# A perceiver layer with shared and routed experts on one core: the engines' order laid out anew from the last attention to the first slot

## The edit

1. **The list from the last attention on** (`plan()`, from tile 3) is written anew. `unit` and `lead` are gone. In their place there are three steps for each unit: `hid` (hidden product, TensorE), `feat` (GELU and the two parts, ScalarE and VectorE) and `down` (TensorE), each with its own place. The remainder `xl` and the copy of the routing sums (`rz`) have places of their own too.
2. **Units run expert by expert.** `unit_at` now gives expert n // 16 and half (n // 8) % 2: units 8 to 15 already need all four tiles, and the splits of the second expert are needed only from unit 16 on.
3. **Bias rows later.** SyncE loads `rows` after the transposed context of tile 1. VectorE copies the matmul's result into `mix` without them and adds them in `bias_folds`, before it adds `mix` to x. The last, short part of a context tile gets a semaphore of its own, waited for before the last block of `W`.
4. **The norm's output is added to x on GpSimd**, after the eight scatters, no longer by VectorE in each `norm3`; the final adds wait for it (`x3_ready`).
5. `lsum2` has two columns, so that the second softmax of a tile can run before the first one's sum is used.

The core of the diff; of the order's two lists a few lines stand for all:

```diff
-        order += [("S", t + 1, 0), ("S", t + 1, 1), *having(c, "xn2T"), *having(late, "xn3T"),
+        order += [("S", t + 1, 0), ("S", t + 1, 1), *having(c, "xn2T"), *having(late, "xn3T", "xl"),
...
-              ("proj", c), ("norm3", late), ("norm2", c), ("split", 0), ("W", t, 0, 3), ("split", 1),
-              ("xn2T", c), ("xn3T", late), ("W", t, 3, 6), ("split", 2), ("split", 3), ("tq", c), ("W", t, 6, 9),
...
+              ("proj", c), ("W", t, 0, 1), ("norm3", late), ("split", 0), ("norm2", c), ("split", 1), ("W", t, 1, 2),
+              ("split", 2), ("split", 3), ("W", t, 2, 7), ("split", 4), ("W", t, 7, 9), ("xn2T", c), ("xn3T", late),
...
+              ("hid", 7), ("split", 9), ("feat", 5), ("feat", 6), ("xn3T", t), ("down", 4), ("xl", t), ("route", 3),
+              ("feat", 7), ("rz", ), ("down", 5), ("sigmoid", ), ("hid", 8), ("top2", ), ("indices", ), ("hid", 9),
...
+              ("down", 26), ("down", 27), ("hid", 29), ("slot_rows", ), ("down", 28), ("feat", 29), ("hid", 30),
+              ("feat", 30), ("hid", 31), ("down", 29), ("down", 30), ("feat", 31), ("down", 31), ("tables", )]
...
-        lsum2 = sb("lsum2", [P, 1])
+        lsum2 = sb("lsum2", [P, 2])
...
-            return (n // J) % SHARED, n % J, n // (SHARED * J)
+            return n // (2 * J), n % J, (n // J) % 2
...
             load_ctx(0)
+            load_ctxT(1)
             sp.dma_start(rows[:, :], rows_d.partition_broadcast(P)).then_inc(rows_in, 16)
-            load_ctxT(1)
...
+            for t in range(T):
+                pool.tensor_tensor(xs[:, t, :], xs[:, t, :], xn[:, t, 0:D], ALU.add).then_inc(x3_ready, 1)
...
-                    pe.wait_ge(ctx_in[t % 2], 32 * (t // 2 + 1))
+                    pe.wait_ge(ctx_in[t % 2], 16 * (t // 2 + 1))
...
+                if k == KT - 1:
+                    pe.wait_ge(ctx_rest_in[t % 2], 16 * (t // 2 + 1))
...
-            def unit(n):
-                unit_down(n)
-                if n + LEAD < UNITS:
-                    unit_hidden(n + LEAD)
...
-            dve.wait_ge(rows_in, 16)
-            dve.tensor_tensor(mix[:, :], bank(PO, 0, D), rows[:, 0:D], ALU.add).then_inc(fold_dve, 1)
+            dve.tensor_copy(mix[:, :], bank(PO, 0, D)).then_inc(fold_dve, 1)
...
                 dve.wait_ge(fold_dve, 2)
+                dve.wait_ge(rows_in, 16)
+                link(dve.tensor_tensor(mix[:, :], mix[:, :], rows[:, 0:D], ALU.add))
...
-                dve.wait_ge(xn3_ready, t + 1)
-
-                link(dve.tensor_tensor(xs[:, t, :], xs[:, t, :], xn[:, t, 0:D], ALU.add))
...
             def add_picked(k):
+                dve.wait_ge(x3_ready, T)
                 dve.wait_ge(picked_in[k], 16)
```

More of the change, by code:

```diff
@@ L79, in plan @@
     t, c, late = T - 1, T - 2, T - 3
-    order += [("T", t, 0), ("probT", late), ("T", t, 1), ("mixT", c), ("T", t, 2), ("z", late), ("T", t, 3),
-              ("proj", c), ("norm3", late), ("norm2", c), ("split", 0), ("W", t, 0, 3), ("split", 1),
-              ("xn2T", c), ("xn3T", late), ("W", t, 3, 6), ("split", 2), ("split", 3), ("tq", c), ("W", t, 6, 9),
[L83 to L96, removed]
@@ L302, in build @@
         y_ready, y_out = sem("y_ready"), sem("y_out")
+        x3_ready = sem("x3_ready")
         H_BANKS = (0, 1, 4)
@@ L333, in load_ctx @@
                 sp.dma_start(ctx[t % 2][:, :, 0:KT - 1, :], ctx_d[t]).then_inc(ctx_in[t % 2], 16)
-                sp.dma_start(ctx[t % 2][0:KREM, :, KT - 1, :], ctx_rest_d[t]).then_inc(ctx_in[t % 2], 16)
+                sp.dma_start(ctx[t % 2][0:KREM, :, KT - 1, :], ctx_rest_d[t]).then_inc(ctx_rest_in[t % 2], 16)
             load_ctxT(0)
@@ L772, in _ @@
                     "xn2T": chain_xn2T, "tq": chain_tq, "sc": chain_scores, "v": chain_v,
-                    "probT": chain_prob2T, "z": chain_z, "xn3T": chain_xn3T, "lead": unit_hidden,
-                    "unit": unit, "route": route, "rank": ranks, "slot_rows": lambda: slot_rows(0, 1)}
+                    "probT": chain_prob2T, "z": chain_z, "xn3T": chain_xn3T, "hid": unit_hidden,
+                    "down": unit_down, "route": route, "rank": ranks, "slot_rows": lambda: slot_rows(0, 1)}
             for what, *args in ORDER:
@@ L893, in exp2 @@
                 act.wait_ge(nb2_ready, t + 1)
-                act.activation(prob2[:, :], sm[:, :], ACT.Exp, bias=nb2[:, :], accum_out=lsum2[:, :]
+                act.activation(prob2[:, :], sm[:, :], ACT.Exp, bias=nb2[:, :], accum_out=lsum2[:, t % 2:t % 2 + 1]
                                ).then_inc(prob2_ready, 1)
@@ L932, in stage @@
                 act.activation(hhi[:, n % LEAD, :], hraw[:, n % LEAD, :], ACT.Copy).then_inc(hhi_ready, 1)
-            def unit(n):
-                if n + LEAD < UNITS:
-                    stage(n + LEAD)
             def route():
@@ L966, in _ @@
             mine = {"T": probT_copy, "exp": exps, "xn2T": xn2T_copy, "tq": tq_copy, "exp2": exp2,
-                    "probT": prob2T_copy, "xn3T": xn3T_copy, "split": split, "unit": unit,
-                    "lead": stage, "sigmoid": route, "gates": gates,
+                    "probT": prob2T_copy, "xn3T": xn3T_copy, "split": split,
+                    "feat": stage, "sigmoid": route, "gates": gates,
                     "slot_down": first_split_down}
@@ L1141, in x2_add @@
                 dve.wait_ge(prob2_ready, t + 1)
-                link(dve.reciprocal(linv[:, 1:2], lsum2[:, :]))
+                link(dve.reciprocal(linv[:, 1:2], lsum2[:, t % 2:t % 2 + 1]))
                 dve.wait_ge(z_ps, t + 1)
@@ L1301, in _ @@
                     "norm2": norm2, "norm3": norm3,
-                    "tq": c2_dot, "sc": softmax2, "v": v_copy, "z": x2_add, "xn3T": split_x,
+                    "tq": c2_dot, "sc": softmax2, "v": v_copy, "z": x2_add, "xl": split_x,
                     "split": lambda q: split_low(q, q % J, q // J % 2),
-                    "unit": unit, "lead": stage, "sigmoid": route, "top2": top2,
+                    "feat": stage, "rz": route, "top2": top2,
                     "indices": indices, "hot": mark, "choices": choices, "place": place,
```

22 lines of the change are left out of this document (19 added, 3 removed).

## The computation

```python
x = x + cross_attention(layernorm(x), ctx, ctx, Wq,bq, Wk,bk, Wv,bv, Wo,bo)   # one head, 1601 keys
x = x + causal_self_attention(layernorm(x), Wq,bq, Wk,bk, Wv,bv)              # 64 tokens of a sequence
y = layernorm(x)                                                              # the expert layer gets this
def ffn(x):                                                                   # x here is y
    routing = sigmoid(x @ centroids.T)
    _, top_idx = top_k(sigmoid(raw + routing_bias), 2)                        # of 8 experts
    shared = sum(gelu(x @ Wfc_sh[n].T) @ Wproj_sh[n].T for n in range(2))     # F = 1024 each
    routed = sum over a token's two experts of softmax(gate) * (gelu(x @ Wfc_r[e].T) @ Wproj_r[e].T)
    return x + shared + routed
x = x + ffn(y)
```

## The kernel as it stood

| what | us |
|---|---|
| median of 3 runs (lowest to highest) | 261.04 (259.86 to 261.11) |
| the profiled execution's own time | 261.1 |
| its span, first to last instruction | 259.3 |
| TensorE busy | 246.6 (95% of the span) |
| VectorE, ScalarE, GpSimd busy | 153.6, 136.8, 46.9 |
| mean granted clock of TensorE | 0.991 |

### One profiled run, no edit

The page is one execution under the profiler, slowest core; times in us unless marked ns, Lnnn a source line. Parts: engine busy times, 40 slices in busy tenths (PEclk is TensorE's granted clock), DMA queues, the critical chain, the costliest instruction groups (busy, mean ns, idle before and its releaser), DMA issues.

```text
span 259.3 us, 5119 instructions
## 1 busy us (share of the span) xinstructions
PE 246.6 (95%) x1908; PEld 210.6 (81%) x1908; DVE 153.6 (59%) x374; ACT 136.8 (53%) x265; POOL 46.9 (18%) x77
## 2 busy tenths in 40 slices
PE   8999899999999799978999999999999999999993
PEld 8757536366366579968999989999999999999992
DVE  1832334454745759748783535666677777776764
ACT  1225205152154475996855826666666666666650
POOL 5100000000100001004107600231211222126520
PEclk9999799999999999999999999999999999999998
DMA  7999999999997999910802237899999999951052
GB/s 255 428 424 365 429 423 436 385 421 404 379 373 268 325 316 409 433 83 0 306 21 78 88 102 250 280 348 373 350 362 349 351 351 357 362 240 43 20 162 81
DMA packets 14254, 74.12 MB, mean 286 GB/s; under 512 B 1524, under 2 KB 8956, under 8 KB 9884
## 3 DMA queue, kind: packets, MB, share of 16 engines
q1 hardware_dynamic: 12700, 70.59, 72.1%
q0 software_dynamic: 1008, 2.76, 2.8%
q10 hardware_dynamic: 528, 0.52, 0.6%
HBM read 67.56 MB, written 6.32 MB: 285 GB/s over the span
## 4 chain that ended last, share of the span: by engine, by line
PE 72%; DMA 9%; ACT 7%; DVE 6%; issue 2%; SPq 1%; POOL 0%; DVEq 0%; ACTq 0%
PE psum L500 62%; DMA rows<-rows_dram 9%; PE psum L746 5%; PE psum L589 2%; ACT L928 1%; ACT hraw L928 1%; ACT whi L911 1%; PE psum L768 1%; ACT hhi L932 1%; DVE stats L1020 1%; DVE xn L1027 1%; PE psum L811 1%; PE psum L636 1%; DVE xs L1144 1%; ACT L894 0%
## 5 line engine op out<-in xcount | busy, mean ns | idle before, releaser
L500 PE MATMUL psum<-xrowT,ring 128*128 128x128 f32 x480 | 58.4, 275 | 0.6 <-DVE xrowT L1289 0.6
L500 PEld LDWEIGHTS psum<-xrowT,ring 128*128 128x128 f32 x480 | 56.2, 192 | 0.8 <-issue 0.8
L1297 DVE TENSOR_TENSOR dlo<-ring,dhi 128x1024 fp32r<-128x1024 f32 x30 | 37.1, 1235 | 4.6 <-ACT dhi L952 4.6
L1316 DVE TENSOR_TENSOR slot_hlo<-slot_h,slot_hhi 128x512 fp32r<-128x512 f32 x30 | 20.8, 692 | 29.3 <-ACT slot_hhi L980 29.3
L978 ACT ACTIVATE slot_h<-psum 128x512 f32<-128x512 f32 x30 | 18.0, 600 | 36.0 <-PE psum L500 36.0
L500 PE MATMUL psum<-dhi,slot_hhi 128*128 128x256 f32 x120 | 36.3, 302 | 0.1
L500 PE MATMUL psum<-dhi,slot_hlo 128*128 128x256 f32 x120 | 33.8, 282 | 0.0
L500 PE MATMUL psum<-dlo,slot_hhi 128*128 128x256 f32 x120 | 33.8, 282 | 0.0
L952 ACT ACTIVATE dhi<-ring 128x1024 fp32r<-128x1024 f32 x30 | 31.2, 1040 | 0.0
L492 POOL DMA_INDIRECT results_dram<-y_rows,result_row x13 | 16.9, 1301 | 69.8 <-DMA results_dram<-y_rows,result_row 54.6
L500 PE MATMUL psum<-ctx,probT 128*64 128x256 f32 (+1 forms) x208 | 25.5, 392 | 0.0
(11 more groups left out here) (198 smaller groups left out, 443.7 us busy)
## 6 DMA issues: line engine op xcount, KB each, us to landing
ring<-experts_dram SPq DMA_DIRECT2D x15, 2048.0 KB, 7.8
ctx<-ctx_dram SPq DMA_DIRECT2D x4, 3072.0 KB
ctxT_start<-ctxT_start_dram SPq DMA_DIRECT2D x4, 2048.0 KB, 17.9
ctxT_rest<-ctxT_rest_dram SPq DMA_DIRECT2D x4, 1154.0 KB, 20.3
raw<-experts_dram SPq DMA_DIRECT2D x2, 2048.0 KB, 13.8
slot_x_dram<-empty_row SPq DMA_DIRECT2D x1, 1935.0 KB, 14.3
xrow<-slot_x_dram SPq DMA_DIRECT2D x15, 129.0 KB, 7.2
squares<-squares_dram SPq DMA_DIRECT2D x1, 1285.0 KB, 14.4
```

Of the source, the lines that this page charges most:

```text
L500: return pe.matmul(out, lhsT, rhs, start=first, stop=last)
L1297: dve.tensor_tensor(dlo[b % 2][:, steps, :], ring[b][:, steps, C * P:STEP_W], dhi[b % 2][:, steps, :].bitcast(F32), ALU.subtract).then_inc ...
L1316: dve.tensor_tensor(slot_hlo[:, half, :], slot_h[:, half, :], slot_hhi[:, half, :].bitcast(F32), ALU.subtract).then_inc(slot_hlo_ready, 1)
```

## A guess before measuring

TensorE was taken as the bound, busy 246.6 of 259.3 us, so only idle time could go. Gains of 1.1 + 2.8 + 0.6 = 4.5 us off 261.1 gave 256.5 us, range 254.2 to 259.0.

## Timing with the edit

Faster: a run takes 2.6% less time than it did.

| | before | after |
|---|---|---|
| median (lowest to highest) | 261.08 (259.86 to 263.71, 4 runs) | 253.71 (253.22 to 254.18, 4 runs) |
| profiled execution: time, span | 261.1, 259.3 | 253.5, 251.8 |
| TensorE busy, mean granted clock | 246.6, 0.991 | 243.1, 0.999 |

The ratio is 0.9736 (95% interval 0.9699 to 0.9774). Forecast were 256.5 us and a range of 254.2 to 259.0: the direction is right, the gain of the span (7.5 us) is larger than the 4.5 worked out.

The account below looks back on a forecast made before the run.

Parts of the forecast that it names:

- Part 1: Bias rows at the front: VectorE's wait for their DMA goes, 1.1 us gained, between 0.5 and 2.7.
- TensorE goes on at about 27.2: 1.0 us gained: Front: without the rows' wait VectorE copies the transposes at once, so TensorE resumes earlier than 28.19.
- Part 2: Last attention to the ranks: new order removes most of 4.4 us TensorE idle time, gain 2.8 us.
- The 1.6 of small waits: Shared stage: waits expected to remain in the new order, 1.2 us at four places plus 0.4 overlooked.
- so at most 12.7 us of idle time can go; the change removes no matmul: Whole kernel: TensorE busy 246.6 of 259.3 us, so only idle time was counted as removable.
- TensorE reaches `hid` 8: Shared stage: without waits at 111.2, from 79.3 plus 22.1 us other work and 14 half units at 0.70.
- Part 3: First slot: six half units cover the copy of the first rows, so TensorE's 0.6 us wait goes.
- So the read back is over 8 us early: First slot: ranks come 12 half units, 8.4 us, earlier, so the first rows are read back in time.
- D: Rival, larger gain: part 2 all but whole (4.2), front 2.4 with slow stretch gone, 0.6 more; 253.9 us, chance 0.12.
- A: Rival, slower: tile 3's chain keeps its 29.5 us, TensorE stands still 8.1 us; 263.1 us, chance 0.05.
- B: Rival, no change: bias rows land behind the next context at 39.7, delaying tile 1's transposes 3.9 us; 261.6 us, chance 0.05.
- C: Rival, small gain: many small waits leave part 2 only 0.5 to 1 us; 258.6 us, chance 0.18.

Follow-up runs that it names:

- e2: The changed kernel with the bias rows as before (loaded ahead of the second transposed context, added at once): 255.10 us, ratio 0.9804.
- e8: The kernel before with one move alone, six blocks of `W` ahead of `xn2T` of tile 2 instead of three: 259.27 us, ratio 0.9966.
- e1: The kernel before with the bias rows' change alone (loaded after the second transposed context, added in `bias_folds`): 259.61 us, ratio 0.9962.
- e4: The changed kernel with the wait for the bias rows and the five additions moved on VectorE behind the maxima of tile 1: 252.78 us, ratio 0.9659.
- e5: e4 with the 2 MB ring load on SyncE moved behind the four reads of first rows: 252.15 us, ratio 0.9644.
- e9: e5 with the float32 routing products of tiles 0, 1 and 2 put together with that of tile 3 on TensorE: 253.36 us, ratio 0.9740.
- e10: The changed kernel with twelve small unused float32 products added, all in one place ahead of `hid` 16: 262.42 us, ratio 1.0075.
- e11: The changed kernel with twelve small unused float32 products added, one ahead of each of `hid` 16 to 27: 258.80 us, ratio 0.9948.

## Afterwards

### Why the prediction was off

**Part 1, nearly right in size, for one of its two reasons.** 1.1 forecast, 1.4 in the profiles, 1.0 to 1.2 alone and 1.4 (255.10 less 253.71) on top of the new order. Rows at 34.5, worked out 34.7; the low clock gone and the late maxima eating its gift, as said. What failed is the 1.0 us of "TensorE goes on at about 27.2: 1.0 us gained" as a gain of its own, without the clock. e2 and e8 keep the wait and have full clock in their profiles, and their transposes start at 42.19 and 41.95, only 0.4 to 0.6 us later than after; the counterpart of e8, e1, starts them at 41.79. So 0.8 to 1.0 of the 1.4 between the two profiles came from one execution's low clock, not from the wait. By the times, e1 gains nothing on the executions of before that had full clock (259.61 against 259.57), and 1.9 on the others; the changed kernel gains 0.6 on the two executions of e2 with the fuller clock (254.28) and 2.2 on the other two. That the medians gave 1.2 and 1.4, so near to the 1.1, is luck in part: about half of the executions had the low clock. What the queue costs with the rows late was then found in e4: 0.9 us still lay there.

**Part 2, right in mechanism, too small.** 2.8 forecast as 4.4 less 1.6. The 4.4 held. Two things failed.
- The 1.6 of small waits, "0.3 each at `xn2T`, `v`, `probT` of tile 3 and at the `down` behind `sigmoid`", and "0.4 for what I overlook": what came is 0.3 at `xn2T`, next to nothing at the others. The chain took 20.2 us, not 21.4; its sections were under their estimates (2.8, 4.1, 3.5, 2.95, 1.1, 0.7, 4.95 against 3.3, 3.5, 3.8, 3.2, 1.7, 0.4, 5.5), only `proj` to `xn2T` and `z` to the addition over. Worth 1.3 us.
- The step "so at most 12.7 us of idle time can go; the change removes no matmul". The busy time was taken as fixed, and 1.8 us of the stage went out of it: 0.9 in the units, of which 0.5 was time of waits that is booked as busy, 0.5 in the pieces of `W`, 0.4 in the rest. The steps "22.1 us are other work" and 0.70 for a half unit took a half unit in a row of its like for all: the 35 of that stretch took 27.6 us, 0.79 each, and the other work 19.0. So "TensorE reaches `hid` 8" 31.9 us behind the start of the stage became 30.2. This is the largest error, and no rival had it.

**Part 3, half right.** The wait for the copy (0.6) went, but 0.4 came for the read. "So the read back is over 8 us early" failed: the ranks were early as said (slot rows' indices at 119.5), but the step took the scatters' landings as they were. The ring load, moved by nobody, is released by the last split (issued at 123.3 before, well ahead of the scatters, at 129.4 now) and falls among them: the slowest of the eight landings went from 3.8 us to 7.9 (median 2.9 to 3.2). e5 shows it by taking the load away from there.

**Sum.** 4.5 + 1.3 (small waits) + 1.8 (busy time) + 0.3 (part 1) - 0.4 (part 3) = 7.5, the difference of the spans. Against the executions of before with full clock (259.57) the changed kernel gains 5.9, about what the stage alone gives (6.0).

**The rivals.** D gave 253.9, but by another way: "part 2 all but whole" came true (4.4 less 0.3), its 2.4 for the front did not. The hit of its number rests on the 1.8 us it did not know. A fell with the chain's length, B with the rows' landing, C with the waits that did not come. The slots and the additions on GpSimd cost nothing, as forecast.

### What to carry to other kernels

When an order is laid out anew, don't bound the gain by the idle time alone: the modelled busy time of a stage with many hand-overs holds a few per cent that also moves (here 1.8 of 68 us), so measure the stage from start to start. When a single profile has a stretch of low clock, look at the granted clock of the timed runs too, before its price is booked as a gain of every execution. Small products that look like clutter may be the cover of a wait (e9), and thin ones in a row may cost the clock (e10). After a step is pulled forward, look at what is now issued beside it on the DMA engines: here a load that nobody moved took back the rows' lead, and putting it behind them, with the late addition behind the maxima, gave 1.6 us more.

### What the hardware showed that was not expected

- The granted clock fell to 0.50 under a TensorE busy 1.00, when only 128x8 float32 products ran (e10), and not when each stood between products of 256 columns (e11).
- The same idle gap of 1.0 to 1.6 us near 28 had the low clock behind it in one profiled execution of three, and the kernel before has a mean granted clock of 0.993 or less in 31 of 53 timed executions, 0.997 or more in the others. On the chip of the first experiments the two groups are 1.9 us apart.
- VectorE's remainder `xl`, 128x256, took 0.42 us at 104.3 and 0.61 at 107.3, and `xn` 0.41 at 101.3 and 0.64 at 105.1; GpSimd was busy from 104.4 to 108.2, with a one-column operation up to 105.1 and wide ones from there on. `xl` took 0.61 before, too, with GpSimd's copies under way (121.75 to 124.0).
